# Between a recurrence and a dense stage: where scales and weight splits are made, and in what order the tiles are worked

## What was changed

- The largest values of the modulation weight, the router weight, the norm weight and the other constants are taken in sixteen slots in blocks 0 to 5 of the recurrence, as are their powers of two, the split router weight and the split modulation weight. ScalarE makes the high part of the latter in blocks 3 and 4, and VectorE the low part in block 5. Blocks 0 to 5 of ScalarE and VectorE stand outside their loop. The tile of the split weight has a place of its own.
- The index setup of VectorE moves ahead of the first block.
- After the recurrence only the largest x and the largest state are reduced. GpSimd issues the first two loads of x in the last block.
- For tile 0 the chunks, additions, high parts and low parts are interleaved, the modulated product waits for one part at a time, and tile 1 is quantised after them.
- In all tiles chunks 2 and 3 are both made in subtile 1 (before: 2 in subtile 1, 3 in subtile 2), the quantising passes are in subtiles 1 and 2 (before: 2 and 3), the low parts are made one subtile sooner or ahead of the wait, and the logits are read ahead of the quantising pass.
- The row factor d is not scaled in advance; the scale is applied with it to each output row.

```diff
--- before.py
+++ after.py
...
@@ -561,9 +567,9 @@
 
 
 
-        CHUNK_AT = {0: (0, 1), 1: (2,), 2: (3,)}
-        HI_AT = {0: (0,), 1: (1,), 2: (2,), 3: (3,)}
-        LO_AT = {1: (0, 1), 2: (2,), 3: (3,)}
+        CHUNK_AT = {0: (0, 1), 1: (2, 3)}
+        HI_AT = {0: (0,), 1: (1,), 2: (2, 3)}
+        LO_AT = {1: (0,), 2: (1,), 3: (2, 3)}
 
         def pe_quant(t, chunks):
             for m in chunks:
@@ -582,11 +588,11 @@
 
         def pe_tile(b, half, more=True):
             t = b * 2 + half
-            if more:
+            start = isinstance(t, int) and t == 0
+            if more and not start:
                 pe_quant(t + 1, CHUNK_AT[0])
-            nc.tensor.wait_ge(x_lo_ready, (t + 1) * K)
-            if isinstance(t, int) and t == 0:
-                nc.tensor.wait_ge(mod_ready, 1)
+            if start:
+                nc.tensor.wait_ge(mod_ready, K)
             x = xt[half]
             for s in range(SUB):
                 u, par = t * SUB + s, s % 2
@@ -597,6 +603,8 @@
                     nc.tensor.wait_ge(y_ready, u - 1)
                 def product(dst, weights):
                     for k in range(K):
+                        if s == 0 and weights is mod_hl:
+                            nc.tensor.wait_ge(x_lo_ready, t * K + k + 1)
                         for hx, hw in PARTS:
                             ins = nc.tensor.matmul(dst, x_operand(b, half, s, hx, k), weights[:, hw, k, :],
                                                    start=(k == 0 and (hx, hw) == PARTS[0]),
@@ -613,6 +621,8 @@
                 for k in range(K):
                     ins = nc.tensor.transpose(TRB[par][:, k * P:(k + 1) * P], x[:, k, s * P:(s + 1) * P], ident)
                 ins.then_inc(tr_ready, 1)
+                if start and s == 0:
+                    pe_quant(1, CHUNK_AT[0])
 
         def pe_xe_t(e, c):
 
@@ -789,7 +799,14 @@
             nc.scalar.sem_inc(act_turn, 1)
             nc.scalar.activation(xparts[par][:, v], src, ACT.Copy).then_inc(xpart_ready, 1)
 
-        def act_block(n, par, unscale, spread=True, split=True, move=True):
+        def act_mod_hi(k):
+
+            if k == 0:
+                nc.scalar.wait_ge(mod_scaled, 1)
+            nc.scalar.activation(mod_hl[:, 0, k], mod_sb[:, k], ACT.Copy,
+                                 scale=small[:, 43:44]).then_inc(mod_hi_ready, 1)
+
+        def act_block(n, par, unscale, spread=True, split=True, move=True, mod_hi_at=()):
             for s in range(SB):
                 at = n * STEP2 + 2 * s
                 for j in range(2):
@@ -814,6 +831,8 @@
                     act_part(n + 2, par, 1)
                 if move and s == 5:
                     act_move(n - 1, 1 - par)
+                if s in mod_hi_at:
+                    act_mod_hi(mod_hi_at[s])
 
         def act_chunks(t, chunks):
 
@@ -902,7 +921,11 @@
             act.reg_load(unscale, small[0:1, 1:2].bitcast(i32))
             act_block(0, 0, unscale, move=False)
             act_block(1, 1, unscale)
-            with act.Fori(1, NBLK // 2 - 1) as i:
+            act_block(2, 0, unscale)
+            act_block(3, 1, unscale, mod_hi_at={4: 0, 6: 1, 7: 2})
+            act_block(4, 0, unscale, mod_hi_at={2: 3})
+            act_block(5, 1, unscale)
+            with act.Fori(3, NBLK // 2 - 1) as i:
                 act_block(2 * i, 0, unscale)
                 act_block(2 * i + 1, 1, unscale)
             act_block(NBLK - 2, 0, unscale, split=False)
@@ -910,9 +933,13 @@
             act_move(NBLK - 1, 1)
 
             act.wait_ge(hmax_ready, 1)
-            act_chunks(0, range(K))
+            act_chunks(0, (0, 1))
             act.wait_ge(ys_ready, 1)
-            act_x_hi(0, 0, 0, range(K))
+            act_x_hi(0, 0, 0, (0,))
+            act_chunks(0, (2,))
+            act_x_hi(0, 0, 0, (1,))
+            act_chunks(0, (3,))
+            act_x_hi(0, 0, 0, (2, 3))
             act_tile(0, 0)
             act_tile(0, 1)
             with act.Fori(1, B - 1) as b:
@@ -997,7 +1024,47 @@
             else:
                 v.tensor_tensor(xparts[par][:, 2], xres, xparts[par][:, 1], ALU.subtract).then_inc(xparts_ready, 1)
 
-        def dve_block(n, par, more=True):
+        def dve_tops(slot):
+
+            v = nc.vector
+            mod_top, route_top, nw_top = small[:, 36:37], small[:, 37:38], small[:, 35:36]
+            if slot < 4:
+                v.tensor_reduce(small[:, 56 + slot:57 + slot], mod_sb[:, slot], AX.X, ALU.max,
+                                apply_absolute_value=True).then_inc(mod_top_step, 1)
+            elif slot == 4:
+                for n, part in enumerate((ys_flat, vecs[:, 0:K], vecs[:, K:2 * K], nw_t)):
+                    v.tensor_reduce(small[:, 22 + n:23 + n], part, AX.X, ALU.max, apply_absolute_value=True)
+            elif slot == 5:
+                v.tensor_reduce(small[:, 27:28], route_sb, AX.XY, ALU.max, apply_absolute_value=True)
+                v.wait_ge(mod_top_step, 4)
+                v.tensor_reduce(small[:, 26:27], small[:, 56:60], AX.X, ALU.max).then_inc(tops_in, 1)
+            elif slot == 6:
+                v.wait_ge(tops_out, 1)
+                for ins in pow2(mod_top, small[:, 43:44], small[:, 44:45], small[:, 45:46]):
+                    chain(ins())
+                v.sem_inc(mod_scaled, 1)
+            elif slot == 7:
+                for ins in pow2(route_top, small[:, 50:51], small[:, 51:52], small[:, 52:53]):
+                    chain(ins())
+            elif slot == 8:
+                v.tensor_scalar(small[:, 21:22], nw_top, float(H), None, ALU.mult)
+                chain(v.tensor_scalar(small[:, 17:18], nw_top, float(H) ** 0.5, None, ALU.mult))
+                chain(v.tensor_scalar(route_sb, route_sb, small[:, 50:51], None, ALU.mult))
+            elif slot == 9:
+                for ins in pow2(small[:, 17:18], small[:, 18:19], small[:, 19:20], small[:, 20:21]):
+                    chain(ins())
+            elif slot == 10:
+                v.tensor_scalar(nw_s, nw_t, small[:, 18:19], None, ALU.mult)
+                chain(v.tensor_copy(route_hl[:, 0], route_sb))
+            elif slot == 11:
+                v.tensor_tensor(route_hl[:, 1], route_sb, route_hl[:, 0], ALU.subtract)
+            else:
+                k = slot - 12
+                v.wait_ge(mod_hi_ready, k + 1)
+                v.scalar_tensor_tensor(mod_hl[:, 1, k], mod_sb[:, k], small[:, 43:44], mod_hl[:, 0, k],
+                                       ALU.mult, ALU.subtract).then_inc(mod_ready, 1)
+
+        def dve_block(n, par, more=True, tops_at=()):
             v = nc.vector
             for s in range(SB):
                 at = n * STEP2 + 2 * s
@@ -1026,6 +1093,8 @@
                     dve_part(n + 2, par, 1)
                 if more and s == 4:
                     dve_part(n + 2, par, 2)
+                if s in tops_at:
+                    dve_tops(tops_at[s])
                 if s == SB - 1:
 
                     v.tensor_reduce(hmax[:, bass.ds(n, 1)], hring_flat[par], AX.XY, ALU.max,
@@ -1088,24 +1157,25 @@
             nb, nh = (b, 1) if half == 0 else (b + 1, 0)
             for s in range(SUB):
                 u, par = t * SUB + s, s % 2
+                if add and s == SUB - 1:
+                    dve_x_lo(nb, nh, t + 1, LO_AT[s])
                 v.wait_ge(xc_ready, u + 1)
                 if not (isinstance(t, int) and t == 0 and s < 2):
                     v.wait_ge(xn_ready, u - 1)
-                v.tensor_tensor(yrow[par], XCB[par][:, :], drow(b), ALU.mult).then_inc(y_ready, 1)
+                v.scalar_tensor_tensor(yrow[par], XCB[par][:, :], small[:, 48:49], drow(b), ALU.mult,
+                                       ALU.mult).then_inc(y_ready, 1)
 
                 if not (isinstance(t, int) and t == 0 and s == 0):
                     dve_finish(*before(b, half, s), u - 1, 1 - par)
 
                 if add:
                     dve_add(nb, nh, t + 1, CHUNK_AT.get(s, ()))
-                if quant and s >= 2:
-                    dve_quant(b + 1, half, t + 2, (s - 2,))
+                if not (isinstance(t, int) and t == 0 and s == 0):
+                    dve_low(*before(b, half, s), u - 1, 1 - par)
+                if quant and s in (1, 2):
+                    dve_quant(b + 1, half, t + 2, (s - 1,))
                 if add and s < SUB - 1:
                     dve_x_lo(nb, nh, t + 1, LO_AT.get(s, ()))
-                if not (isinstance(t, int) and t == 0 and s == 0):
-                    dve_low(*before(b, half, s), u - 1, 1 - par)
-                if add and s == SUB - 1:
-                    dve_x_lo(nb, nh, t + 1, LO_AT[s])
 
         def drow(b):
             return d_flat[:, bass.ds(b * H, H)]
@@ -1196,21 +1266,6 @@
             for par in range(2):
                 v.wait_ge(xblk_in[par], 16)
                 x_max(par, par)
-            with dve.Fori(0, NBLK // 2 - 1) as i:
-                dve_block(2 * i, 0)
-                dve_block(2 * i + 1, 1)
-            dve_block(NBLK - 2, 0, more=False)
```

(100 more changed lines are left out.)

## The computation

```python
# x: (8, 1024, 512) f32, cond: (8, 512)
def step(h, z_t):                       # layer 0, a recurrence over 1024 positions
    gate = sigmoid(h @ Wh.T + z_t @ Wz.T + b)
    h_new = tanh(h * leak + gate * z_t)
    return (h_new, h_new)
h = scan(step, cond, x over time)       # all states kept
s = max(max|h| / 127, 1e-5)             # one scale over every state
q = clip(round(h / s), -128, 127)
x = x + (q @ w_int8.T) * s * weight_scale.T + bias
# layer 1: modulation, RMS norm, router, 8 experts
ys = cond / sqrt(512)
d = rsqrt((ys * ys) @ (weight * weight) + 1e-8)
y = ((x * ys) @ weight) * d
xn = y * rsqrt(mean(y * y) + 1e-5) * norm_weight
logits = xn @ router_w.T + router_b     # softmax, top 1024 rows of each expert
... # fc1, gelu, fc2 of the experts, weighted scatter-add, divided by the sum of gates
x = x + moe(y)
```

## Baseline

| what | value |
|---|---|
| time, median of 3 | 3702.71 us |
| the profiled execution's own time; its span | 3704.43 us; 3702.0 us |
| TensorE busy over the span | 3438.4 us (93%) |
| VectorE, ScalarE busy over the span | 2322.7 us (63%), 1669.8 us (45%) |
| TensorE busy in 1760 to 1800 (recurrence), granted clock | 38.85 us, 1.00 |
| TensorE busy in 1820 to 1840 (between the stages), granted clock | 8.97 us, 0.59 |
| TensorE busy in 1840 to 1900 (start of the dense stage), granted clock | 42.97 us, 0.85 |
| TensorE busy in 1900 to 1950 (dense stage), granted clock | 44.96 us, 1.00 |

### Profiler output for the unedited kernel

The page is one execution under the profiler, slowest core; times in us unless marked ns, Lnnn a source line. Parts: engine busy times, 40 slices in busy tenths (PEclk is TensorE's granted clock), DMA queues, the critical chain, the costliest instruction groups (busy, mean ns, idle before and its releaser), DMA issues.

```text
span 3702.0 us, 170314 instructions
## 1 busy us (share of the span) xinstructions
PE 3438.4 (93%) x69009; PEld 2422.8 (65%) x69009; DVE 2322.7 (63%) x9214; ACT 1669.8 (45%) x7877; POOL 226.6 (6%) x182
## 2 busy tenths in 40 slices
PE   7999999999999999999788854999999999999998
PEld 6999999999999999999644422444444444444444
DVE  6666666666666666666665568767666666666561
ACT  2555555555555555555466633323232332332230
POOL 1000000000000000000000000120111111110101
PEclk9999999999999999999899976999999999999999
DMA  2000000000000000000034432131322222222211
GB/s 82 10 10 9 10 10 9 10 10 9 10 10 9 10 10 9 10 10 9 27 125 157 159 128 72 64 88 59 81 63 77 68 72 71 68 74 66 75 54 23
DMA packets 118166, 177.82 MB, mean 48 GB/s; under 512 B 75305, under 2 KB 75305, under 8 KB 109234
## 3 DMA queue, kind: packets, MB, share of 16 engines
q1 hardware_dynamic: 99378, 126.25, 9.6%
q0 software_dynamic: 18688, 50.34, 6.5%
HBM read 126.20 MB, written 50.35 MB: 48 GB/s over the span
## 4 chain that ended last, share of the span: by engine, by line
PE 84%; ACT 6%; DVE 5%; issue 4%; DVEq 0%; DMA 0%; ACTq 0%; POOLq 0%; SPq 0%; POOL 0%
PE bank L516 38%; PE bank L675 18%; PE bank L657 18%; PE bank L558 5%; PE bank L601 3%; ACT arena L797 3%; ACT arena L803 1%; ACT arena L857 1%; PE bank L623 1%; ACT arena L835 1%; DVE arena L1351 1%; PE bank L576 1%; DVE arena L1431 0%; DVE arena L1067 0%; DVE arena L1094 0%
## 5 line engine op out<-in xcount | busy, mean ns | idle before, releaser
L516 PE MATMUL bank<-arena 128*128 128x32 f16 x49152 | 1405.4, 177 | 52.3 <-ACT arena L803 2.5
L516 PEld LDWEIGHTS bank<-arena 128*128 128x128 f16 x49152 | 1302.9, 96 | 172.9 <-ACT arena L803 113.2
L1011 DVE TENSOR_TENSOR_SCAN bank<-arena 128x32 f32<-128x32 f32 x2048 | 477.0, 233 | 530.3 <-ACT arena L797 513.6
L675 PE MATMUL bank<-arena 128*128 128x512 f16 x3072 | 675.1, 379 | 2.2 <-DVE arena L1465 2.2
L657 PE MATMUL bank<-arena 128*128 128x512 f16 x3072 | 671.9, 381 | 3.8 <-issue 3.8
L797 ACT ACTIVATE arena<-bank 128x16 f32<-128x16 f32 x2048 | 382.4, 187 | 636.5 <-PE bank L516 636.3
L657 PEld LDWEIGHTS bank<-arena 128*128 128x128 f16 x3072 | 298.7, 98 | 369.9 <-issue 12.2
L675 PEld LDWEIGHTS bank<-arena 128*128 128x128 f16 x3072 | 295.5, 97 | 356.7 <-DVE arena L1465 2.7
L558 PE MATMUL bank<-arena 128*128 128x64 bf16 x10240 | 465.2, 192 | 0.0
L1019 DVE TENSOR_TENSOR arena<-arena 128x16 f16<-128x16 f32 x2048 | 360.3, 176 | 138.1 <-ACT arena L807 0.4
L803 ACT ACTIVATE arena<-bank 128x16 f16<-128x16 f32 x2048 | 378.4, 185 | 141.2 <-DVE bank L1011 0.5
(11 more groups left out here) (200 smaller groups left out, 2351.8 us busy)
## 6 DMA issues: line engine op xcount, KB each, us to landing
arena<-fc_t_dram SPq DMA_DIRECT2D x64, 1024.0 KB, 9.1
arena<-x_scan_dram SPq DMA_DIRECT2D x128, 128.0 KB, 2.2
arena<-x_feat_dram POOLq DMA_DIRECT2D x16, 1024.0 KB, 6.3
out_dram<-arena SPq DMA_DIRECT2D x64, 256.0 KB, 2.0
xn_rows<-arena SPq DMA_DIRECT2D x64, 256.0 KB, 2.0
arena<-d_dram SPq DMA_DIRECT2D x1, 2048.0 KB, 7.7
arena<-fc_b_dram SPq DMA_DIRECT2D x8, 256.0 KB, 9.8
arena<-wh_t_dram SPq DMA_DIRECT2D x1, 1024.0 KB
```

The lines of the kernel that those rows point to most:

```text
L516: ins = nc.tensor.matmul(step_sums(par, m, s), w[:, k, m * P:(m + 1) * P], step_states(h, k), start=False, stop=False, skip_group_check=True)
L675: ins = nc.tensor.matmul(banks[2 + c % 2][:, :], mid[:, a, f, c * P:(c + 1) * P], fc2_hl[:, b, f, :], start=(f == 0 and (a, b) == (0, 0)), ...
L1011: v.tensor_tensor_scan(step_v(j).rearrange("p c w -> p (c w)"), gate[:, c, :].rearrange("p c w -> p (c w)"), zl[par][:, s, c, :].rearrange ...
```

## Forecast, written ahead of the run

It took a dependent chain holding TensorE to bound the start, TensorE the steady dense stage, and a 0.56 us gap the recurrence's inserts: 3702.7 - 18 - 22 + 5 = 3667.7, rounded to 3668 us, range 3652 to 3684.

## Timing with the edit

Run time went down by 1.5%.

The changed kernel takes 3649.46 us (median of 4 runs, 3647.88 to 3650.16) against 3703.64 us (3701.93 to 3705.81) for the kernel before in the same comparison: a ratio of 0.9854, 95% interval 0.9842 to 0.9866, so 54 us faster.

What follows compares the result with a forecast made beforehand.

Steps and rivals of the forecast that it cites:

- The start: Between recurrence and dense stage: first modulated product ends 22 us earlier, tile 1's work gives back about 4; 18 us gained.
- The recurrence: Sixteen inserted VectorE slots, mostly 0.5 to 0.8 us, meet a 0.56 us gap before the next scan: 5 us lost.
- The order inside the tiles: Steady dense stage: TensorE waits 33.7 us in 280 us; the new order gains two thirds, 22 us.
- the limit that was feared: Subtile 1, two chunks on ScalarE: new wait 2 us more than it removes in 15 tiles; slower overall: 0.03.

## Looking back

### Why the gain was larger than forecast

**Main cause.** The change gained 54 us. By the traces about 20 us come from the start of the dense stage and 36 us from the order of VectorE's work inside the 16 tiles, with next to nothing paid in the recurrence; the expert stage took 2.6 us more. With the old order put back inside the tiles and all else kept the kernel took 3679.98 us, by the ratios 32 us more than the changed one. That kernel still waits for one low part at a time at each tile's start, which the traces' 36 us include. Two pieces of the order carry its gain, and only together. One is quantising a subtile sooner, and chunk 3 with it. The other is a new spacing of the parts of x: the last high part a subtile sooner, the last low part ahead of VectorE's wait for the last subtile's product, and low parts 1 and 2 later, out of the subtiles that are now full. With the quantising passes put back late (and low parts 1 and 2 to their old subtiles) the changed kernel took 3689.81 us, 40 us more. The same passes moved sooner alone in the kernel before made it 18 us slower, and the last high and low part moved sooner alone gained nothing. With both pieces in place the third, reading the logits first, made no measurable difference (3652.76 us without it, a ratio of 0.9855 against 0.9854).

**The start, forecast at 18 us, was right: 19.6 us.** The step said that the first modulated product would end at about 1843.5 instead of 1865.5, and that tile 1's int8 product would give back 4 us. It ended at 1843.6, and the second subtile's product started at 1848.60 instead of 1866.68, 18.1 us earlier. The rest, 1.5 us, came up to the end of tile 0. The clock between the stages behaved as before: TensorE waited 5.63 us for the quantised states, and the granted clock over 1820 to 1840 was 0.54 (before 0.59). But over 1840 to 1900 it was 1.00 (before 0.85): in the kernel before, waits of 7.6 and 6.2 us still followed there, and the products behind them started at the lower clock. That agrees with the Trainium skill, TensorE: Matmul & The Clock Gate, section "Part 1: The HAM clock gate", by which the array's clock is 1.2 GHz after idle time and 2.4 GHz with sustained activity.

**The recurrence, forecast at 5 us lost, cost too little to be told from the scatter.** This step failed. It took the sixteen inserts as partly longer than the gap, from the 0.56 us of idle time that stand ahead of a scan. From the first product of the recurrence (48.94 before, 48.11 after) to its last product with leak (1828.24 and 1827.95) it took 1779.30 us before and 1779.84 after. To its last reduction four traces without the inserts took 1777.3 to 1779.7 us and four with them 1777.3 to 1781.7, 1.4 us more on average. The index setup moved ahead of the first product did not delay it either. What decides is not the idle time of one row but the distance in starts: a reduction of 0.68 us in a slot started 0.60 us ahead of the next scan, which started on time. The gap is about as large as the inserts. With a second reduction of 0.68 us in each slot the recurrence took 7.4 us longer, 0.46 us for each slot: beyond the gap VectorE's work is paid in large part, inside it hardly anything is. Over 48 to 140, where the slots lie, TensorE was 96% busy in the changed kernel and VectorE 70%; neither share tells that.

**The order inside the tiles, forecast at 22 us, gave 36.** This is the term that was mis-sized most. The forecast took the 33.7 us of TensorE's waits in 280 us and cut a third of them. Two things were wrong with it.

First, a wait costs more than its own length. Timeline of TensorE in the kernel before, around the end of one tile and the start of the next, then at a tile's start in the kernel after:

```profile
2006.87 3.11 PE L601 MATMUL bank<-arena 128*128 128x512 f16 x24
2009.82 0.63 PE L614 MATMUL bank<-arena 128*128 128x128 f32 x4
...
2014.97 2.76 PE L601 MATMUL bank<-arena 128*128 128x512 f16 x12
2018.49 0.53 PE L601 MATMUL bank<-arena 128*128 128x64 f16 x12 [0.76 <-DVE arena L1082]
2018.86 0.63 PE L614 MATMUL bank<-arena 128*128 128x128 f32 x4
...
2020.37 1.91 PE L576 MATMUL bank<-arena 128*128 128x512 bf16 x8 [0.88 <-DVE arena L1051]
...
2022.86 3.12 PE L601 MATMUL bank<-arena 128*128 128x512 f16 x24 [0.58 <-DVE arena L1067]
```

```profile
1965.04 0.63 PE L622 MATMUL bank<-arena 128*128 128x128 f32 x4
...
1965.52 1.90 PE L582 MATMUL bank<-arena 128*128 128x512 bf16 x8
...
1967.26 3.11 PE L609 MATMUL bank<-arena 128*128 128x512 f16 x24
```

From the transposes to the int8 product it is 1.51 us against 0.48, and from there to the modulated product 2.49 against 1.74: 1.78 us, where the two waits are given as 1.46. From a subtile's product to its transposes it is 3.89 us with the wait of 0.76 for the logits and 2.95 without one. So each of these waits delays what follows by 0.15 to 0.18 us more than it is listed with. And in the last tile the 2.85 us wait was followed by a product at the lower clock, which the forecast didn't look at. The product there in the kernel before, then in the kernel after:

```profile
2163.51 5.66 PE L601 MATMUL bank<-arena 128*128 128x512 f16 x24 [2.85 <-DVE arena L1067]
```

```profile
2109.81 3.12 PE L609 MATMUL bank<-arena 128*128 128x512 f16 x24
```

That one tile gave 5.6 us; the other fourteen gave 2.2 us each. The sum comes out: over the stage the listed waits fell from 35.2 us in 55 places to 8.0 us in 12, which is 27.2 us; 43 waits fewer at about 0.17 us are 7 us; the last tile's product at full clock is 2.5 us. That is an estimate of 37 us, from these rows, against 36.4 measured.

Second, the waits were treated as separate, with a third cut off for a crowded ScalarE. They are not separate: VectorE does its work in one order, and what is moved ahead moves the rest behind. Alone in the kernel before, the last high and low part made sooner removed 9.4 us of waits, and the wait for the quantised tile grew by 9.3: 3702.48 us, no gain. The logits read first removed 13.8 us of waits; the one for the quantised tile went from 12.0 to 34.9 us: 3706.33 us, 4 us slower. Quantising sooner removed the 12.0 us; the waits for logits and low parts grew from 23.2 to 54.2 us: 3719.98 us, 18 us slower. Three parts that gain nothing or lose add up to -22 us, while the whole order was worth 32. TensorE's period got shorter only where the quantising was sooner and the low parts were spaced anew: 17.93 us in place of 20.13, with 8.0 us of waits left in 276 us. Which of the moves of the parts the quantising needs was not run apart.

VectorE's order shows in single rows too. In the changed kernel the read of a subtile's logits stands behind the addition to x. Where that addition waited for the load of x, TensorE waited for the logits; VectorE's row, then TensorE's:

```profile
1974.57 1.29 DVE L1129 TENSOR_TENSOR arena<-arena 128x512 f32<-128x512 f32 x2 [3.60 <-DMA arena<-x_feat_dram]
```

```profile
1976.12 0.53 PE L609 MATMUL bank<-arena 128*128 128x64 f16 x12 [0.88 <-DVE arena L1151]
...
1989.51 1.92 PE L582 MATMUL bank<-arena 128*128 128x512 bf16 x8 [0.38 <-ACT arena L843]
```

VectorE sat idle for 3.60 us and did not take the later work first. That agrees with the Trainium skill, PSUM — Partial Sum Buffer, section "Engine vs sequencer instructions", which calls the queues of ScalarE and VectorE strictly first in, first out.

**What a wait does to the clock.** With the old order put back in the changed kernel, TensorE's waits were fewer than in the kernel before (the one for the low parts was down from 9.4 to 0.9 us), but the period was 20.21 us. At every second tile from 1916 to 2101 the clock went to its lower level; in one of them it was 1.2 GHz (0.50) from 2042 to 2044, behind a wait of 0.94 us. Its tiles without such a spell took 19.7 us, so the five spells cost about 8 us. That is clock that the complete order doesn't lose, and it is part of the 32 us that this kernel is slower by. It is no part of the 36 us between the traces of before and after, apart from the last tile: over 1870 to 2110 the granted clock of both was 1.00 throughout.

**ScalarE was not the limit that was feared; the load of x is the larger new wait.** The forecast saw a new wait on ScalarE where two chunks fall into one subtile: it came to 2.3 us, 0.38 us in each of six tiles, as in the row at 1989.51. But VectorE's wait for x rose: rows of VectorE's waits in the kernel before (1890 to 2140) and after (1860 to 2110).

```profile
DVE arena L1060 <- DMA arena<-x_feat_dram: 0.7, 3, 0.3
```

```profile
DVE arena L1129 <- DMA arena<-x_feat_dram: 37.6, 14, 3.8
```

The load of a tile's x can start only once the last transposes of the tile that holds its place are done, and the quicker tiles leave it less time. x was late in all fourteen tiles. In the first two VectorE waited 1.6 to 1.7 us for it, TensorE not at all, and they took 17.2 us. In six it waited 3.5 to 3.8 us, TensorE then waited 0.8 to 1.1 us for the logits, and they took 18.2 to 18.5. In the six between them it waited 1.9 to 2.2 us, TensorE had only the wait for ScalarE, and they took 17.7. All tiles at 17.2 would be some 10 us less, an estimate from these lengths; no run had x loaded sooner. With the logits read late in the changed kernel (3652.76 us) TensorE waits 0.7 us in each tile, the tiles take an even 18.09 us, and VectorE waits 1.0 us for x in most of them, at another place: for example up to 1869.1, where TensorE's wait ends at 1876.2. So one wait takes the place of the others, at nearly the same length of a tile. That no late read would hurt had not been expected. That it stands behind fewer passes there than in the kernel before, as the low parts are spread over the subtiles, is a likely reason, but no run shows it apart.

**Left open.** The expert stage took 2.6 us more after the last transposes of the dense stage (1525.3 against 1522.7 us). In the seven other traces it took 1521.7 to 1524.9 us: 1521.7 to 1523.5 in the three built on the kernel before, 1523.3 to 1524.9 in the four built on the changed one. Its largest waits of TensorE are the same row by row; what decides was not looked for. Why the clock falls isn't settled either, and the length of the wait alone doesn't tell: it fell at five of fourteen tiles behind waits of 0.93 to 0.94 us, at two behind 1.5 us, at five behind 2.5 to 2.6 us, and at none behind 0.88 us. The interleaving of tile 0, the wait for one low part at a time and the earlier load of x were not run apart from the earlier scales.

### What to carry to other kernels

Where one engine waits at several points of a loop for one in-order helper, take the waits as one budget: moving one piece ahead only moves the wait, or makes it worse, and a piece that loses alone (quantising sooner, 18 us) can be the very one that carries the gain in company (40 us). Size such a change by the distance of starts over a whole turn of the loop, with and without the waits, not by the waits' lengths (here each cost 0.15 to 0.18 us more than its row says), and then ask which other wait, here a load, will end the shorter turn. Work moved into a latency-bound recurrence is nearly free up to the gap between its start and the next dependent operation's start (0.6 us here), and is paid in large part beyond it.

### What was not expected of the hardware

- TensorE's clock fell to half behind a wait of under one microsecond. In the changed kernel with the old tile order the granted clock was 0.65 in 2040.5 to 2042 and 0.50 in 2042 to 2044, after a wait of 0.94 us, ahead of which lay only two shorter ones in the same tile (0.28 and 0.77 us); tiles with such a spell took about 1.7 us more. The kernel before had the waits of 0.9 us at every tile and none of these spells from 1870 to 2150.
- A wait shown as 0.88 us delayed the next start by 1.03 us, one shown as 0.58 us by 0.75 us, and one shown as 0.76 us by 0.94 us, against the same sequence without waits.
